# Per-head products of a megakernel: bank assignment and the form of the up products

### What is the reference?

```python
x = x + _L0_ffn_ref(_L0_cond_ref(x, cond_512, ...), L0_ffn_w_gate_up, L0_ffn_w_down)
x = x + _L1_ffn_ref(_L1_cond_ref(x, cond_512, ...), L1_ffn_up, L1_ffn_down, L1_ffn_perm)

def _L1_ffn_ref(x, up, down, perm):          # x (128, 32, 512); H, Dh, M = 16, 32, 128
    unperm = jnp.argsort(perm)
    t = x.reshape(b * l, Dm)
    t = t[:, perm]
    t = t.reshape(b * l, h, d)
    t = jnp.einsum('bhd,hdm->bhm', t, up)
    t = jax.nn.gelu(t, approximate=False)
    t = jnp.einsum('bhm,hmd->bhd', t, down)
    t = t.reshape(b * l, h * d)
    t = t[:, unperm]
    return t.reshape(b, l, Dm)
```

### Which lines change?

The heads' products take six banks in turn (2 to 7), head `h` the bank `h % 6`; before it was four banks, head `r` of each group always the same one. The sums of the down products go to banks 0 and 1, which are the two gathering banks; before they had banks 4 and 5. Gathered high parts and gathered low parts are summed in a bank each, no longer in one sum, and are copied to SBUF as two f32r tiles of two buffers each. The up weights are split into `up_hi` (ScalarE) and `up_lo` (GpSimd), and each head's f32 product becomes three f32r products: high by high, low weights by high, high weights by low.

```diff
-                tp = sb("tp", [P, J, TOK], F32, second)
+                up_hi, up_lo = (sb(f"up_{n}", [P, J, HM], F32R, second) for n in ("hi", "lo"))
+                tp_parts = [sb(f"tp_{n}", [P, 2, TOK], F32R, second) for n in ("hi", "lo")]
...
-        perm_banks, head_banks, sum_banks = bank[0:2], (bank[2], bank[3], bank[6], bank[7]), bank[4:6]
+        perm_banks, head_banks = bank[0:2], bank[2:8]
+        sum_banks = perm_banks
...
+                pool.wait_ge(N.up_split, 1)
+                pool.wait_ge(S.hid_ready, NF)
+                G.tensor_tensor(up_lo[:], up[:], up_hi[:].bitcast(F32), ALU.subtract).then_inc(N.up_split, 1)
...
-                def permute(q, parts=(0, 1)):
-                    if q >= 2 and 0 in parts:
-                        pe.wait_ge(N.t_ready, q - 1)
+                def permute(q, part):
+                    if q >= 1:
+                        pe.wait_ge(N.t_ready, 2 * (q - 1) + part + 1)
                     halves = [slice(hh * HN, (hh + 1) * HN) for hh in range(2)] if q == 0 else [slice(0, TOK)]
...
+                    for hh, own in enumerate(halves):
+                        if q == 0:
+                            pe.wait_ge((N.z_high, N.z_ready)[part], SUBS // 2 * (hh + 1))
+                        for j in range(J):
+                            last = MM(perm_banks[part][:, own], gather[:, j, P * q:P * (q + 1)],
+                                      (z_hi, z_lo)[part][:, j, own], start=(hh == 0 and j == 0),
+                                      stop=(hh == len(halves) - 1 and j == J - 1))
+                    last.then_inc(N.perm_ready, 1)
 
                 def heads_up(q):
-                    pe.wait_ge(N.t_ready, q + 1)
-                    if q >= 1:
-                        pe.wait_ge(N.act_done, HPQ * q)
-                    for r in range(HPQ):
-                        own = slice(CH * r, CH * (r + 1))
-                        MM(head_banks[r][:, :], up[own, q, :], tp[own, q, :], start=True, stop=True
-                           ).then_inc(N.first_ready, 1)
+                    pe.wait_ge(N.t_ready, 2 * (q + 1))
+                    t_hi, t_lo = (t[:, q % 2, :] for t in tp_parts)
+                    for n, (w, t) in enumerate(((up_hi, t_hi), (up_lo, t_hi), (up_hi, t_lo))):
+                        for r in range(HPQ):
+                            h, own = HPQ * q + r, slice(CH * r, CH * (r + 1))
+                            if n == 0 and h >= len(head_banks):
+                                pe.wait_ge(N.act_done, h - len(head_banks) + 1)
+                            last = MM(head_banks[h % len(head_banks)][:, :], w[own, q, :], t[own],
+                                      start=(n == 0), stop=(n == 2))
+                            if n == 2:
+                                last.then_inc(N.first_ready, 1)
 
                 def heads_down(n):
...
-                    if n >= 2:
+                    if n < 2:
+                        pe.wait_ge(N.t_ready, 2 * (J - 1) + n + 1)
+                    else:
                         pe.wait_ge(N.out_ready, n - 1)
...
                 for q in range(1, J):
-                    permute(q, [0])
+                    permute(q, 0)
                     heads_up(q - 1)
-                    permute(q, [1])
+                    permute(q, 1)
...
+                act.wait_ge(N.up_in, 16)
+                act.wait_ge(S.second_ready, NF)
+                nc.scalar.activation(up_hi[:], up[:], ACT.Copy).then_inc(N.up_split, 1)
...
                 def rows_of_heads(q):
-                    dve.wait_ge(N.perm_ready, q + 1)
-                    V.tensor_copy(tp[:, q, :], perm_banks[q % 2][:, :]).then_inc(N.t_ready, 1)
+                    if q >= 2:
+                        dve.wait_ge(N.first_ready, HPQ * (q - 1))
+                    for part in range(2):
+                        dve.wait_ge(N.perm_ready, 2 * q + part + 1)
+                        V.tensor_copy(tp_parts[part][:, q % 2, :], perm_banks[part][:, :]).then_inc(N.t_ready, 1)
```

More of the change, by code:

```diff
@@ L153, in __init__ @@
             self.up_in = sem("up_in")
+            self.up_split = sem("up_split")
             self.hd_in = sem("hd_in")
@@ L1176, in _ @@
                 pe.wait_ge(N.onehot, J)
-                permute(0)
-                pe.wait_ge(N.up_in, 16)
+                permute(0, 0)
+                permute(0, 1)
+                pe.wait_ge(N.up_split, 2)
                 pe.wait_ge(N.hd_in, 16)
                 for q in range(1, J):
-                    permute(q, [0])
+                    permute(q, 0)
                     heads_up(q - 1)
-                    permute(q, [1])
+                    permute(q, 1)
                 heads_down(0)
@@ L1238, in activate @@
                     act.wait_ge(N.first_ready, h + 1)
-                    nc.scalar.activation(hid1[:, h, :], head_banks[h % HPQ][:, :], ACT.Gelu).then_inc(N.act_done, 1)
+                    nc.scalar.activation(hid1[:, h, :], head_banks[h % len(head_banks)][:, :], ACT.Gelu).then_inc(N.act_done, 1)
                 for h in range(HEADS):
```

### What did one profiled run look like?

How to read it: one execution, slowest core, us unless ns; L and a number is a source line. 1 busy time by engine, 2 the same in 40 slices (tenths; PEclk the granted TensorE clock), 3 DMA queues, 4 the chain that set the end, 5 groups by cost and what they waited for, 6 DMA issues and landing times.

```text
span 176.4 us, 2424 instructions; the slowest of 8 cores (174.7 to 176.4 us)
## 1 busy us (share of the span) xinstructions
PE 165.5 (94%) x912; PEld 132.5 (75%) x912; DVE 74.9 (42%) x192; ACT 51.5 (29%) x91; POOL 75.2 (43%) x84
## 2 busy tenths in 40 slices
PE   7949799999999999999999999999999999999990
PEld 7738468889888888888888888887788899965320
DVE  7895887245524412304040404324254374541350
ACT  6350492004314223418131313110400000617640
POOL 8388870009942584491725446960000000440044
PEclk9999969999999999999999999999999999999996
DMA  6699748803499996135040000000015337460014
GB/s 157 192 237 306 240 133 238 289 28 91 136 215 309 246 301 220 44 143 178 4 134 0 0 0 0 0 4 0 0 63 183 97 108 188 95 184 39 0 63 178
DMA packets 15243, 22.24 MB, mean 126 GB/s; under 512 B 1824, under 2 KB 10656, under 8 KB 14976
## 3 DMA queue, kind: packets, MB, share of 16 engines
q1 hardware_dynamic: 10912, 12.98, 26.1%
q10 hardware_dynamic: 3680, 7.01, 13.2%
q0 software_dynamic: 640, 2.10, 3.7%
HBM read 15.01 MB, written 3.15 MB: 103 GB/s over the span
## 4 chain that ended last, share of the span: by engine, by line
PE 81%; ACT 5%; DVE 5%; DMA 3%; issue 2%; POOLq 1%; POOL 1%; SPq 0%; ACTq 0%
PE bank L922 17%; PE bank L924 16%; PE bank L923 16%; PE bank L849 11%; PE bank L655 4%; ACT hid L1239 3%; DMA const<-in_const 3%; PE bank L1161 3%; PE bank L559 2%; PE bank L1146 2%; PE bank L560 2%; DVE h L614 1%; ACT z_hi L870 1%; PE bank L1172 1%; POOLq L932 1%
## 5 line engine op out<-in xcount | busy, mean ns | idle before, releaser
L918 POOL TENSOR_TENSOR u_lo<-raw,u_hi 128x1024 fp32r<-128x1024 f32 (+1 forms) x11 | 26.6, 2416 | 44.7 <-ACT d_hi L912 30.4
L924 PE MATMUL bank<-z_hi,u_lo 128*128 128x512 f32 (+1 forms) x84 | 32.7, 390 | 0.0
L922 PE MATMUL bank<-z_hi,u_hi 128*128 128x512 f32 (+1 forms) x84 | 32.7, 389 | 0.0
L923 PE MATMUL bank<-z_lo,u_hi 128*128 128x512 f32 (+1 forms) x84 | 32.7, 389 | 0.0
L1295 DVE TENSOR_TENSOR hid<-hid,bank 128x512 f32<-128x512 f32 (+1 forms) x11 | 7.6, 688 | 57.2 <-PE bank L924 57.2
L849 PE MATMUL bank<-taps,xin 128*126 128x128 f32 (+1 forms) x192 | 23.4, 275 | 0.0
L849 PEld LDWEIGHTS bank<-taps,xin 128*126 128x126 f32 (+1 forms) x192 | 22.4, 190 | 0.7 <-issue 0.4
L1006 POOL DMA_INDIRECT picked<-x_columns,pcol_i x4 | 4.0, 1008 | 35.6 <-DMA x_columns<-columns 34.7
L923 PEld LDWEIGHTS bank<-z_lo,u_hi 128*128 128x128 f32 (+1 forms) x84 | 15.6, 185 | 3.6
L924 PEld LDWEIGHTS bank<-z_hi,u_lo 128*128 128x128 f32 (+1 forms) x84 | 15.6, 185 | 3.5
L922 PEld LDWEIGHTS bank<-z_hi,u_hi 128*128 128x128 f32 (+1 forms) x84 | 15.6, 185 | 3.4
(11 more groups left out here) (156 smaller groups left out, 233.3 us busy)
## 6 DMA issues: line engine op xcount, KB each, us to landing
raw<-in_gu ACTq DMA_DIRECT2D x7, 512.0 KB, 4.8
raw<-in_dn ACTq DMA_DIRECT2D x7, 256.0 KB, 6.2
raw<-in_gu SPq DMA_DIRECT2D x3, 512.0 KB, 7.9
taps<-taps SPq DMA_DIRECT2D x8, 192.0 KB, 3.4
taps<-taps SPq DMA_DIRECT2D x4, 288.0 KB, 3.3
xin<-in_xc SPq DMA_DIRECT2D x1, 1024.0 KB, 8.3
res<-in_xr SPq DMA_DIRECT2D x1, 1024.0 KB, 7.1
x_rows<-res SPq DMA_DIRECT2D x4, 256.0 KB, 2.3
```

The source lines that it names most:

```text
L918: last = G.tensor_tensor(low, src, high.bitcast(F32), ALU.subtract)
L922: MM(dst, a_hi, b_hi, start=first, stop=False)
L923: MM(dst, a_hi, b_lo, start=False, stop=False)
L924: return MM(dst, a_lo, b_hi, start=False, stop=final)
```

### How long did it take before?

| what | us |
|---|---|
| time before, median of 3 runs (177.33 to 179.06) | 178.07 |
| time of the profiled execution | 178.32 |
| span of its slowest core in the trace (core 4) | 176.4 |
| PE busy in the span | 165.5 (94%) |
| DVE busy | 74.9 (42%) |
| ACT busy | 51.5 (29%) |
| POOL busy | 75.2 (43%) |
| up products, 32 instructions (L1161), busy | 4.6 |
| Gelu of the heads, 16 instructions (L1239), busy | 8.3 |
| copies of the gathered groups, 4 instructions (L1339), busy | 2.8 |

### Did it help?

New time over old: 0.9938, so faster.

The kernel after takes 177.25 us (median of 20 runs), the kernel before 178.11 us (20 runs beside them). The ratio is 0.9938, 95% interval 0.992 to 0.9956: 0.62% or 1.1 us faster (178.11 x 0.0062), clear of the noise and less than the 1.75 us of the forecast. The ratio leaves out three disturbed runs at 199 to 200 us, which the median holds; so it is the better measure.

The account below looks back on a forecast made before the run. After the banks' ring opens, VectorE's copy was to bind at about 2.85 us a period; three periods save about 1.4 us, the last group's products 0.3: 178.07 - 1.75, about 176.3 us, range 175.1 to 178.2.

Parts of the forecast that it names:

- The ring over the banks opens: Last stage: with six banks, up products no longer wait for four Gelus; period falls from 3.30 to about 2.85 us.
- VectorE's copy of the low gathers comes to bind: Between groups: low gathers from 158.60, their copy ends at 160.52 and lets the next up products start at about 160.65.
- Three f32r rounds in 0.8 us in place of 1.0: Up products of each group: issue 0.8 us in place of 1.0, first result after 0.85 us in place of 1.13.
- Earlier sums: Last stage: sums of earlier groups' down products would no longer stand in the way; no separate size given.
- 0.3 us from the last group's shorter products: Last group's up products: their shorter form saves 0.3 us beside the about 1.4 us of the three periods.
- The second copy: Each group's added copy of gathered parts, another 0.69 us, would overlap the up products.
- the splits of the weights: Splitting the up weights would fall where ScalarE and GpSimd wait for TensorE.
- the tail: End of the kernel from 170.82 us: moves forward unchanged.
- Rival: Up products: f32r row groups don't overlap, 3.1 us in place of 1.1, about 183 us; slower by over 1% 0.15.

### Why was the prediction right in direction and too large in size?

The main cause of the outcome: before, one group's four Gelus (2.06 us) had to free four PSUM banks ahead of the next group's up products, and that ring of 3.34 us set the pace. With six banks the Gelus run beside TensorE, and the pace is set by TensorE's own work, gathers and up products; the f32r products make that work shorter. The pace falls to 2.93 to 3.01 us, so three periods save 1.1 us, all that was gained in the stage. With the banks alone the distance from the first group's Gelus to the last group's fell from 10.02 to 9.42 us, with the f32r products alone to 9.53, with both to 8.90.

The points of the prediction, one by one:

- *The ring over the banks opens and VectorE's copy of the low gathers comes to bind.* The first half is right, the second is not. The new loop is TensorE's own order: eight gathers, then the up products. These start 0.32 us behind the last gather, whether the copy had ended 0.31 us before them (first group) or 0.12 us before (in the loop). The way from the low gathers to the next up products was put at 2.05 us through the copy (158.60 to 160.65) and is 2.04 to 2.05; it came out since both ways happen to have that length, which was luck. The old period was read as 3.30 us, from the chain, and the sum then took 0.48 us off it for each group; 3.30 less 2.85 is 0.45. From Gelu to Gelu the old period is 3.34 us.
- *Three f32r rounds in 0.8 us in place of 1.0.* The step that was mis-sized. They hold TensorE for 0.91 us, the f32 products held it for 1.07. About 0.2 us a group stands beside the rounds: without one round the products held it for 0.66 us and not for two thirds of 0.91. The first two periods came out at 2.93 and 2.96 us and not 2.85. The Trainium skill (TensorEngine Tiling (Array Packing), Key Properties) says that a change of the tiling mode drains TensorE, and each group changes from full-array gathers to 32-row products and back. The trace agrees in that a fixed price stands there, 0.1 us at the first round and 0.1 us at the last. The drain itself was not isolated: the first round's weights are also loaded only as its products start (162.64 and 162.65 us), where those of the second round are loaded 0.23 us ahead of theirs (159.80 and 160.03 us), and what that costs was not told apart.
- *Earlier sums (the down products of earlier groups) no longer stand in the way.* Wrong for one group. Ahead of the last up products TensorE has four gathers, 1.13 us, and the first group's down products, 0.99 us, in place of eight gathers, 2.04 us, so the third period is 3.01 us. Together the three periods save 1.1 us and not 1.4.
- *0.3 us from the last group's shorter products.* This gain was not there. With periods counted from Gelu to Gelu, what shorter products save beside the three periods has to show as an earlier first Gelu, and that came 0.02 us later. The saving was half the size and was lost again: the first result came 0.16 us sooner after the up products' start (1.00 us in place of 1.16), but they started about 0.18 us later, since the second group's high gathers waited for the copy of the first group's high part out of the same bank. Given a bank of their own, they gave 0.18 us back, and nothing else moved.
- *The second copy overlaps, the splits of the weights are free, the tail is unchanged.* Right. The split on ScalarE took 0.63 us at 125.7 us and that on GpSimd 1.29 us at 127.8 us; both had ended 24 us ahead of the stage, and neither is in the chain of waits. From the last group's first Gelu to the last down products it stayed at 2.12 us.
- *Rival: the four row groups of f32r products don't overlap, 3.1 us a group.* It did not happen: twelve products took 0.91 us. The Trainium skill (TensorE: Matmul & The Clock Gate, Measured speedup vs the span model) gives 3.07x for four 32-row tiles of 512 columns. Here twelve products one after the other would be 3.1 us at the prediction's 0.26 us each, or 2.8 us at the 0.23 us by which single gathers follow one another: 3.4 or 3.0 times 0.91. The trace agrees that they run side by side.

The sum: the periods brought 0.3 us less than forecast and the 0.3 us of the shorter last products did not come, which is the distance from 1.75 to 1.1 us.

### What carries over to other kernels?

When a ring over buffers is opened, the next loop has to be added up from its own rows, and every way through it by itself: here TensorE's gathers and products in program order, 2.94 us, only 0.4 us under the old 3.34, with the way through VectorE's copy close behind it. A number that comes out doesn't tell which of two equal ways binds; a place where their lengths differ does. In such a loop a shorter instruction saves its time once a period, but its saving ahead of the loop has to be checked by itself, as a new wait at the start can take it back. Where a whole-kernel ratio can't tell parts of 0.3% apart, distances between two events of the stage can, since here they repeat within 0.06 us on the eight cores of every kernel.

### What did the runs show of the hardware that had not been expected?

With few f32r rounds a fixed price weighs: three rounds of four side-by-side products took 0.91 us and two took 0.66, which is about 0.23 to 0.25 us a round and 0.2 us beside them. One f32 product (two matmul instructions in the trace) for each of four heads took 1.07 us, so three f32r products cost 0.85 of one f32 product at this shape. The gains of the two parts, tried apart, add up: 0.60 and 0.49 us against 1.1 us for both. The up products stand in the old ring over the banks and in the new loop, and the f32r form shortens both by nearly the same, 3.34 to 3.18 us in the one and 3.11 to 2.94 in the other; had it shortened only one of them, the gains would not have added up.
